# Nine steps of 16, 32, ..., 32, 16 rows in place of eight of 32, and a later load of the top weights

**Trace summary.** The page is one execution under the profiler, slowest core; times in us unless marked ns, Lnnn a source line. Parts: engine busy times, 40 slices in busy tenths (PEclk is TensorE's granted clock), DMA queues, the critical chain, the costliest instruction groups (busy, mean ns, idle before and its releaser), DMA issues.

```text
span 333.6 us, 3384 instructions; the slowest of 8 cores (323.1 to 333.6 us)
## 1 busy us (share of the span) xinstructions
PE 308.1 (92%) x912; PEld 170.4 (51%) x912; DVE 271.4 (81%) x240; ACT 191.0 (57%) x692; POOL 89.3 (27%) x69
## 2 busy tenths in 40 slices
PE   2753999769999999999999999999999999999997
PEld 1341444235645564556555555565556555655575
DVE  1307396398899999999899989998999899988950
ACT  1111231026587748784778477847774786579623
POOL 4774884038206800681058000000000000000000
PEclk9995999769999999999999999999999999999999
DMA  6576369965994389528951895089506900500000
GB/s 160 164 159 154 75 194 203 208 178 129 228 208 134 75 226 215 141 61 206 225 156 42 228 215 159 6 237 213 170 6 207 228 24 1 189 0 0 3 0 0
DMA packets 18694, 45.27 MB, mean 136 GB/s; under 512 B 4001, under 2 KB 10034, under 8 KB 16626
## 3 DMA queue, kind: packets, MB, share of 16 engines
q1 hardware_dynamic: 15474, 41.48, 48.3%
q0 software_dynamic: 2048, 1.05, 3.3%
q10 hardware_dynamic: 1152, 2.52, 2.5%
HBM read 29.31 MB, written 3.15 MB: 97 GB/s over the span
## 4 chain that ended last, share of the span: by engine, by line
PE 74%; DMA 8%; issue 5%; POOL 4%; SPq 4%; DVE 2%; ACT 2%; DVEq 0%; ACTq 0%
PE Z_odd L690 26%; PE Z_even L690 26%; PE Z L690 14%; POOL gath L378 4%; DMA xs<-fields_scratch 4%; DMA gath<-table,rows_sb 2%; PE G L702 2%; SPq L324 2%; PE S L710 1%; PE Z L670 1%; ACT r L464 1%; PE Z_odd L743 1%; DMA ids_sb<-ids 1%; PE Z L716 1%; PE Z_even L716 1%
## 5 line engine op out<-in xcount | busy, mean ns | idle before, releaser
L378 POOL DMA_INDIRECT gath<-table,rows_sb x64 | 88.8, 1388 | 91.0 <-DMA fields_scratch<-gath 70.5
L416 ACT ACTIVATE high<-raw 128x1024 fp32r<-128x1024 f32 (+1 forms) x64 | 63.4, 1001 | 82.9 <-DVE raw L581 73.0
L581 DVE TENSOR_TENSOR plain<-xs,hs 128x1024 f32<-128x1024 f32 (+1 forms) x56 | 85.3, 1523 | 0.1
L589 DVE TENSOR_TENSOR low<-raw,high 128x1024 fp32r<-128x1024 f32 x56 | 68.4, 1222 | 5.9 <-ACT high L416 5.9
L690 PE MATMUL Z<-plain,w_sb 128*128 128x512 f32 x128 | 64.0, 648 | 8.7 <-DVE plain L581 8.7
L581 DVE TENSOR_TENSOR raw<-xs,hs 128x1024 f32<-128x1024 f32 x56 | 67.5, 1218 | 0.2
L690 PE MATMUL Z_odd<-plain,w_sb 128*128 128x512 f32 x144 | 66.1, 595 | 0.0
L690 PE MATMUL Z_even<-plain,w_sb 128*128 128x512 f32 x144 | 65.8, 594 | 0.0
L453 ACT ACTIVATE direct<-direct 128x32 f32<-128x32 f32 x224 | 47.7, 214 | 0.2
L690 PEld LDWEIGHTS Z<-plain,w_sb 128*128 128x128 f32 x128 | 26.7, 209 | 38.0 <-issue 36.1
L581 DVE TENSOR_TENSOR plain<-xs,y 128x2048 f32<-128x2048 f32 (+1 forms) x18 | 36.6, 2047 | 7.3 <-DMA xs<-fields_scratch 4.1
(11 more groups left out here) (72 smaller groups left out, 214.5 us busy)
## 6 DMA issues: line engine op xcount, KB each, us to landing
xs<-fields_scratch SPq DMA_DIRECT2D x30, 512.0 KB, 9.3
hs<-hs SPq DMA_DIRECT2D x24, 448.0 KB
xf<-fields_scratch SPq DMA_DIRECT2D x16, 256.0 KB
y<-fields_scratch SPq DMA_DIRECT2D x28, 128.0 KB
fields_scratch<-gath SPq DMA_DIRECT2D x24, 128.0 KB, 6.1
w_sb<-w ACTq DMA_DIRECT2D x1, 1024.0 KB
gath<-table,rows_sb POOLq DMA_INDIRECT x64
xq<-fields_scratch SPq DMA_DIRECT2D x8, 128.0 KB
```

The costliest lines, as they stand in the source:

```text
L378: nc.gpsimd.indirect_dma_start(gath[:, slot, g * D:(g + 1) * D], None, table, bass.IndirectOffsetOnAxis(rows_sb[:, at:at + 1], 0)).then_in ...
L416: nc.scalar.activation(to, src, ACT.Copy).then_inc(high_done, 1)
L581: nc.vector.tensor_tensor(to, in0, in1, ALU.mult).then_inc(done[KIND[q]], 1)
L589: nc.vector.tensor_tensor(low[:, place, 0:n, :], raw[:, of, 0:n, :], high[:, place, 0:n, :].bitcast(f32), ALU.subtract).then_inc(low_done, 1)
```

**Starting point.**

| what | before |
|---|---|
| time, median of 3 (lowest to highest) | 337.06 us (335.11 to 337.17) |
| span of the profiled execution, slowest core (all cores) | 333.6 us (323.1 to 333.6) |
| TensorE matmul busy | 308.1 us, 92%, 912 instructions |
| VectorE busy | 271.4 us, 81%, 240 instructions |
| ScalarE busy | 191.0 us, 57%, 692 instructions |
| GpSimd busy | 89.3 us, 27%, 69 instructions |
| moved by DMA | 45.27 MB, 18694 packets |
| chain that ended last | PE 74%, DMA 8%, issue 5%, POOL 4%, SPq 4% |

**Reference program.**

```python
e = stack([tbl_f[ids[:, f]] for f in range(32)], axis=1)        # (2048, 32 fields, 32)
def cin(x, Ws, bs):                                             # W0 (128, 32*32), W1 (128, 64*32), W2 (1, 64*32)
    h, directs = x, []
    for i, (W, b) in enumerate(zip(Ws, bs)):
        z = einsum('bhd,bmd,ohm->bod', h, x, W.reshape(O, H, F))
        z = relu(z + b[None, :, None])
        if i < 2: h, direct = z[:, :O // 2], z[:, O // 2:]
        else:     direct = z
        directs.append(direct)
    return sum(concatenate(directs, axis=1), axis=-1)           # (2048, 64 + 64 + 1)
h = concatenate([cin(e, (W0, W1, W2), (b0, b1, b2)), dense_ctx], axis=1)   # (2048, 145)
h = relu(h @ W_top1 + b_top1)                                   # 512
h = relu(h @ W_top2 + b_top2)                                   # 256
y = h @ W_top3                                                  # (2048, 1)
```

**Modification.** The batch is split into nine steps: 16 rows, seven times 32, 16 rows. Widths, counts of gathers and column ranges follow the step. In a step of 16 rows a matmul covers all 512 columns of a tile, two layer-1 tiles form one product, six tiles are cut in place of seven, and layer 0 of the next step stands behind five of its eight units. The weights of the third layer (w2q) are loaded with the first weights, on ScalarE's queue; the dense inputs and the weights of the top layers are loaded behind the loads of the fourth step, not behind those of the second. Evictions, sums and loads that only get narrower are left out of the diff here.

```diff
+SHORT = ROWS // 2
...
+BANK = 512
...
+L1_SHORT = ((0, 2, PLAIN), (2, 2, PLAIN), (4, 2, PLAIN), (6, 2, PLAIN),
+            (8, 2, CUT), (10, 2, CUT), (12, 2, PLAIN), (14, 2, CUT))
...
-def units_of(layer, s):
-
-    units = L1_UNITS if layer else L0_UNITS if s else L0_FIRST
+def rows_of_steps(batch):
+
+    return [SHORT] + [ROWS] * (batch // ROWS - 1) + [SHORT]
+
+
+def units_of(layer, s, rows):
+    if layer:
+        units = L1_UNITS if rows[s] == ROWS else L1_SHORT
+    else:
+        units = L0_UNITS if s else L0_FIRST
     return [(layer, s, *unit) for unit in units]
-def order(steps):
-
-    inside = 8
-    seq = units_of(0, 0)
-    for s in range(steps):
-        layer1 = units_of(1, s)
+def order(rows):
+
+    seq = units_of(0, 0, rows)
+    for s in range(len(rows)):
+        layer1 = units_of(1, s, rows)
+        inside = 8 if rows[s] == ROWS else 5
         seq += layer1[:inside]
-        if s + 1 < steps:
-            seq += units_of(0, s + 1)
+        if s + 1 < len(rows):
+            seq += units_of(0, s + 1, rows)
         seq += layer1[inside:]
     return seq
-CUT_TILES = [t for at, n, kind in L1_UNITS if kind == CUT for t in range(at, at + n)]
-
+CUT_TILES = sorted({t for units in (L1_UNITS, L1_SHORT) for at, n, kind in units if kind == CUT
+                    for t in range(at, at + n)})
...
-    STEPS = batch // ROWS
+    R = rows_of_steps(batch)
+    STEPS = len(R)
+    FIRST = [sum(R[:s]) for s in range(STEPS)]
+    WIDE = [r * D for r in R]
+    GROUPS = [r // J for r in R]
+    GATHERS = batch // J
...
-        SELECTED = [[Z1[1][:, 0:HW], Z1[1][:, HW:W]], [Z1[0][:, 0:HW], Z1[0][:, HW:W]], [G[:, :], S[:, :]]]
+        SELECTED = [Z1[1][:, 0:BANK], Z1[1][:, BANK:2 * BANK], Z1[0][:, 0:BANK]]
...
                     load_step(s + 1)
-                if s == 0:
+                if s == 2:
                     sp.wait_ge(zsx_clear, 1)
                     sp.dma_start(zsx[0:ND, :], dense).then_inc(dense_in, 16)
-                    for to, src in ((w2q_sb[:, :, :], w2q), (wt1a[:, :], top1a), (wt1b[:, :], top1b),
+                    for to, src in ((wt1a[:, :], top1a), (wt1b[:, :], top1b),
                                     (wt2[:, :, :], top2.rearrange("(k p) n -> p k n", p=P))):
                         sp.dma_start(to, src).then_inc(top_in, 16)
             sp.wait_ge(y_ready, 1)
             sp.dma_start(out.rearrange("b a -> a b"), y_out).then_inc(stored, 16)
             sp.wait_ge(stored, 16)
-        NTOP = 16 * 4
...
+                    pool.wait_ge(selected, N_SELECT)
+                for g in range(GROUPS[s]):
+                    at = FIRST[s] // J + g
                     nc.gpsimd.indirect_dma_start(
...
-                                    (w1_sb[:, :, :], w1, w1_in)):
+                                    (w1_sb[:, :, :], w1, w1_in), (w2q_sb[:, :, :], w2q, w2_in)):
                 act.dma_start(to, src).then_inc(signal, 16)
...
             for k, to in ((0, y[:, 0, :]), (2, xs[:, 0, 1, :])):
-                for half in range(2):
-                    act.wait_ge(selected, 2 * k + half + 1)
-                    last = nc.scalar.activation(to[:, half * HW:(half + 1) * HW], SELECTED[k][half], ACT.Copy)
-                last.then_inc(x_selected[1] if k else y_selected, 1)
+                act.wait_ge(selected, k + 1)
+                nc.scalar.activation(to[:, 0:WIDE[0]], SELECTED[k], ACT.Copy)\
+                    .then_inc(x_selected[1] if k else y_selected, 1)
...
                 wait_used(act, END[0][s])
                 if s >= 2:
                     wait_product(act, END[1][s - 2])
-                cols = slice(0, W if s else HW)
+                w, n = WIDE[s], H if s else H // 2
                 for part in range(2):
-                    nc.scalar.activation(hs[part * H:(part + 1) * H, s % 2, 0, cols], Z0[0:H, cols], ACT.Relu,
-                                         bias=bias_sb[0:H, B_0:B_0 + 1]).then_inc(h_ready, 1)
+                    nc.scalar.activation(hs[part * H:part * H + n, s % 2, 0, 0:w], Z0[0:n, 0:w], ACT.Relu,
+                                         bias=bias_sb[0:n, B_0:B_0 + 1]).then_inc(h_ready, 1)
...
-                    for b in range(2):
-                        cols = slice(b * HW, (b + 1) * HW)
+                    for b in range(WIDE[s] // BANK):
+                        cols = slice(b * BANK, (b + 1) * BANK)
                         last = nc.tensor.matmul(Z[:, cols], weights, features[:, cols], start=(at + k == 0),
                                                 stop=end and k == len(passes) - 1)
...
             pe.wait_ge(select_in, 16)
-            pe.wait_ge(gathered[0], 16 * G_ROWS)
+            pe.wait_ge(gathered[0], 16 * GROUPS[0])
+            qw = WIDE[0] // J
             for k in range(N_SELECT):
                 for j in range(J):
-                    half, part = divmod(j, 2)
-                    last = nc.tensor.matmul(SELECTED[k][half][:, part * QW:(part + 1) * QW], select_sb[:, k, j, :],
-                                            gath[:, 0, :], start=True, stop=True)
-                    if part:
-                        last.then_inc(selected, 1)
+                    last = nc.tensor.matmul(SELECTED[k][:, j * qw:(j + 1) * qw], select_sb[:, k, j, :],
+                                            gath[:, 0, 0:qw], start=True, stop=True)
+                last.then_inc(selected, 1)
```

More of the change, by code:

```diff
@@ L100, in build @@
     NCUT = len(CUT_TILES)
-    SEQ = order(STEPS)
+    SEQ = order(R)
     KIND = [unit[4] for unit in SEQ]
@@ L139, in sem @@
             return ctx.enter_context(nc.semaphore(name))
-        ids_sb = sb("ids_sb", [P, 1 + STEPS * G_ROWS], i32)
-        rows_sb = sb("rows_sb", [P, STEPS * G_ROWS], i32)
+        ids_sb = sb("ids_sb", [P, 1 + GATHERS], i32)
+        rows_sb = sb("rows_sb", [P, GATHERS], i32)
         gath = sb("gath", [P, 2, G_ROWS * D])
@@ L148, in build @@
         hs = sb("hs", [P, 2, NH, W])
[L149 to L152, removed]
+        plain = sb("plain", [P, RING[PLAIN], UNIT[PLAIN] * W])
+        raw = sb("raw", [P, NRAW, UNIT[CUT] * W])
+        high = sb("high", [P, RING[CUT], UNIT[CUT] * W], f32r)
+        low = sb("low", [P, RING[CUT], UNIT[CUT] * W], f32r)
         direct = sb("direct", [P, 2, W])
@@ L179, in build @@
             .rearrange("p (k j m) -> p k j m", k=N_SELECT, j=J)
-        h1 = plain[:, 0, 0, 0:M1 * batch].rearrange("p (m c) -> p m c", m=M1)
-        h2 = plain[:, 0, 1, 0:M2 * batch].rearrange("p (m c) -> p m c", m=M2)
+        h1 = plain[:, 0, 0:M1 * batch].rearrange("p (m c) -> p m c", m=M1)
+        h2 = plain[:, 0, W:W + M2 * batch].rearrange("p (m c) -> p m c", m=M2)
         y_out = v2[0:1, 0:batch]
@@ L198, in build @@
         small_in = sem("small_in")
+        w2_in = sem("w2_in")
         top_in = sem("top_in")
@@ L241, in build, with tiles_of @@
         stored = sem("stored")
+        def tiles_of(buffer, place, n, s):
+            return buffer[:, place, 0:n * WIDE[s]].rearrange("p (n w) -> p n w", n=n)
         def wait_product(engine, q):
@@ L268, in store_fields @@
                 slot, nth = s % 2, s // 2
-                sp.wait_ge(gathered[slot], 16 * G_ROWS * (nth + 1))
+                sp.wait_ge(gathered[slot], 16 * sum(GROUPS[slot:s + 1:2]))
                 if nth:
@@ L287, in load_y @@
                 for b in range(J):
-                    sp.dma_start(y[b * F:(b + 1) * F, slot, :], rows_of(slot, OFF[b] + FAR[b], [(W, F), (1, W)]))\
+                    sp.dma_start(y[b * F:(b + 1) * F, slot, 0:WIDE[s]],
+                                 rows_of(slot, OFF[b] + FAR[b], [(W, F), (1, WIDE[s])]))\
                         .then_inc(y_in[slot], 16)
@@ L296, in load_x_pair @@
                 for half in range(2):
-                    sp.dma_start(xs[64 * half:64 * half + 64, slot, i:i + 2, :],
-                                 rows_of(slot, OFF[2 * half] + i, [(W, 2 * F), (W, 2), (1, W)]))\
+                    sp.dma_start(xs[64 * half:64 * half + 64, slot, i:i + 2, 0:WIDE[s]],
+                                 rows_of(slot, OFF[2 * half] + i, [(W, 2 * F), (W, 2), (1, WIDE[s])]))\
                         .then_inc(x_in[slot][i // 2], 16)
             def load_fold(s):
-                slot = s % 2
+                slot, hw = s % 2, WIDE[s] // 2
                 for half in range(2):
-                    sp.dma_start(xf[64 * half:64 * half + 64, slot, :, :],
-                                 rows_of(slot, 0, [(W, 2 * F), (F // 2 * W, 2), (1, HW)], half * HW))\
+                    sp.dma_start(xf[64 * half:64 * half + 64, slot, :, 0:hw],
+                                 rows_of(slot, 0, [(W, 2 * F), (F // 2 * W, 2), (1, hw)], half * hw))\
                         .then_inc(fold_in[slot], 16)
@@ L310, in load_quarters @@
                     sp.wait_ge(v_done, s - 1)
-                sp.dma_start(xq[:, s % 2, :], rows_of(s % 2, 0, [(QW, J), (W, F), (1, QW)]))\
+                qw = WIDE[s] // J
```

(96 more changed lines are left out.)

32 lines of the change are left out of this document (14 added, 18 removed).

**Forecast.** TensorE, busy without a gap mid-run, and VectorE, nearly so, were taken as the bound, so only start and tail could pay: 337.1 - 4 - 1.5, about 331.5 us, set at 331 us for a less delayed start; range 325 to 337.

**Effect.** Slower: a run takes 3.9% more time than it did.

| what | before | changed |
|---|---|---|
| time, median (lowest to highest) | 336.59 us (335.11 to 337.17) | 348.56 us (345.86 to 370.85) |
| ratio to before, 95% interval | | 1.039 (1.033 to 1.046) |
| span of the profiled execution, slowest core | 333.6 us | 345.6 us |
| mean of the eight cores' spans in it | 328.2 us | 341.9 us |
| DMA packets | 18694 | 20922 |

The 370.85 us is one disturbed execution of four; the ratio leaves it out. The kernel became 3.9% slower, where 331 us had been forecast.

A forecast was written before the change was run, and what follows sets the result against it.

The forecast's parts named there:

- a gain of 1.2 to 1.9 us: Tail: eviction and sum of the last step (1.28 and 1.21 us) and the z1h eviction halve, saving 1.2 to 1.9 us.
- the top layers' other matmuls: Tail: apart from the halved evictions and sum, the matmuls of the top layers stay as they are.
- 15 us earlier: Start: VectorE gets the second step's fields near 51.5 us instead of 66.5 us.
- 11 us of work: Behind the fields' arrival: the new order owes about 0.33 step more, at about 34.5 us a step.
- 4 us remain: Start: net gain of 4 us, from fields 15 us earlier against 11 us of moved work.
- begin 10.5 us earlier: Start: the spread of hs is issued near 31 us instead of 41.52 us, 10.5 to 11 us earlier.
- four gathers fewer: Start: four fewer gathers of 1.21 us GpSimd each ahead of the selection, 4.8 us at best, warm-up matmuls leaving about 2.
- The fields' landing: Start: the second step's last field load lands in 10.5 us instead of 14.55 us, without top weights issued behind it.
- it would idle longer there: Ahead of the second step: TensorE idles longer, the short first step giving less work during the transfers; no size given.
- The strongest way to slower: Start: second step's transfers collide with third step's gathers, fields no earlier than 66, 11 us lost, about 342 us; slower 0.13.

**Why the prediction was wrong.**

**The main cause of the loss** lies at the end, in ScalarE's row sums of the last full step. The prediction gave the tail a gain of 1.2 to 1.9 us, from halved evictions and sums. These did nearly halve (1.28 to 0.74 us and 1.21 to 0.68 us), but the stretch from the last layer-1 eviction to the end grew from 14.2 to 21.4 us. The step that failed is that the top layers' other matmuls would stay as they are. They wait for the row sums of the step before the last. ScalarE makes those in 64 instructions, in an order that gives four rows to each VectorE product, and the short last step has 8 products where a full one has 14. So the sums ran on until 327.2 us on the slowest core, 4.2 us beyond the last layer-1 matmul, where they had ended 3.9 us ahead of it. With these sums made by one VectorE reduction instead, the kernel took 338.8 us in place of 348.6 us (1.4% over the kernel before in the same set of runs, in place of 3.9%), and the stretch was 13.9 us.

**The clock added to it.** TensorE did nothing for 4.2 us, and right behind this wait the granted clock stood at half on every core (0.50 from 328 to 330 us on the slowest), and four 240-column matmul records took 1.5 to 1.9 us. With the sums on VectorE, and so without the wait, four such records took 0.97 us on every core. The Trainium skill (TensorE: Matmul & The Clock Gate, What's actually happening) tells of two levels, 1.2 and 2.4 GHz, with idle time leading to the lower one. The trace agrees for this first fall, on eight cores of eight. Three cores then kept the full clock, and their tails are 19.0 to 19.3 us. On the other five it fell again in the top: the sixteen 256-column records took 6.18 us on the slowest core in place of 3.72 us, and the tails are 21.9 to 23.2 us. This second fall isn't shown to come from the wait: two cores of the kernel before and three with the sums on VectorE have it too, while the profile shows TensorE busy (on one of the former, 2.00 of the 2 us from 323 to 325 us, at a clock of 0.50).

**The start: two terms too large, and a wait left out.** The prediction held that the second step's last fields would reach VectorE 15 us earlier, that 11 us of work move behind this point, and that 4 us remain. The moved work was about right: a steady step takes 34.12 us, and a third of it is 11.4 us. The 15 us were 8.7 us (62.8 to 54.1 us, mean of the cores; 10.6 us from slowest to slowest). Two terms were too large:

- The copies that spread hs, the output of layer 0, were to begin 10.5 us earlier. Their start moved from 38.8 to 32.0 us, 6.8 us. The prediction took 41.5 us from the slowest core, whose copies out of the selection had come late; the four cores without that delay began at 35.8 to 38.2 us. And four gathers fewer, counted at up to 4.8 us, moved the first store to the scratch by only 1.3 us, from 16.0 to 14.7 us. It had followed the issue of its last gather by 2.4 us (13.40 to 15.82 us on the slowest core); now it follows by 6.0 us (8.77 to 14.77 us), waiting for the gather to land while the DMA engines are 83 to 92% busy from 6 to 12 us. That these other transfers hold the gather back is likely, and no run tests it.
- The fields' landing was to shrink from 14.55 to 10.5 us without the top weights behind them. It went from 14.7 to 12.9 us, and moving those loads alone took it to 13.7 us and gave the kernel before nothing sure (ratio 0.997, interval 0.993 to 1.001).

So 8.7 - 11.4 = -2.7 us. To this comes a wait that the prediction didn't have: behind the second step's layer 0 stand three short units and not a full step's six, so the second step's hs is waited for, 2.2 us on every core. Together -4.9 us, and measured were -4.7 us at equal rows (with 17.1 us, half a steady step, added for the 16 rows by which the two kernels differ there).

**The transfers are what the short step exposes.** From 31 to 56 us TensorE worked 16.0 to 18.3 us by core, at a clock of 0.77 to 0.86, where it had worked 22.0 to 24.9 us at 0.91 to 0.98. The prediction saw that it would idle longer there, and counted it too small. Sending the fields ahead of the hs copies made it worse (352.5 us): the DMA engines were 96% busy at 207 GB/s, and VectorE waited 17.4 us for hs, whose copies went out from 35.5 us on and served it at 51.2 us. The Trainium skill (DMA: Bandwidth & Descriptors, Queues, rings and completion order) says that each DMA engine takes the descriptors of a ring in their order. The trace agrees: the copies issued behind the field loads on SyncE's queue are the ones that wait. Two short steps at the start cost more again, 11.2 us at equal rows in place of 4.7 us.

**The strongest way to slower** that the prediction named, at 342 us, was half of it: it had the transfers of the second step, but with the fields no earlier than 66 us, and they came at 55.9 us. It had no word of the end, where most of the loss was made.

**What stays open.** Between the seventh layer-2 product and the last eviction 1.9 us were lost; the VectorE sums gave back 1.1 us (23.5 us before, 24.3 us with them), and the rest was not traced. How the 12.9 us of the fields' landing split into bytes and fixed cost wasn't settled: with half the bytes they took about 9 us. That the 32-row steps of the middle lose nothing is shown: they take 34.12 us in both kernels. What makes the clock fall in the top on some cores and not on others is open too.

**What to carry to other kernels.**

A shorter last step shortens its own evictions, but also the time in which other engines finish what the step before left them. Before it is shortened, list what each engine still owes from the step before, and hold it against the time that remains. A shorter first step likewise pays only if the second step's transfers can start and land in the shorter time; else work is moved from a place where it hid a transfer to one where it adds to the end. And take the terms of a start from several cores, not from the slowest alone.

**What the runs showed of the hardware.**

- A row sum by an activation with an accumulator is two instructions, 0.21 and 0.19 us for 32 columns. They overlap, and one row follows another after 0.21 us, so the 32 rows of a step take about 6.8 us of ScalarE; VectorE reduces the same 128x1024 tile in 1.21 us.
- A wait of 4.2 us of TensorE left its granted clock at half behind it on all eight cores, and four 240-column records took 1.5 to 1.9 us in place of 0.97 us.
- The copies out of the selection matmuls began 6.4 us late on the slowest core of the changed kernel. On other cores of the same execution they followed at once (17.1 us, where the slowest had 22.9 us). The kernel before shows the same on some of its cores. The profile names no releaser on the core itself ("remote"), and no run here explains it.
